# Three reorderings in a transformer tower: query stream and keys, residual and scores, bias passes and turned logits

### What is the reference?

```python
# first attention: gated, squared-ReLU kernel
base = silu(x @ Wbase + bbase)
q = rope(base * q_w + q_b); k = rope(base * k_w + k_b)
kernel = square(relu(q @ k.T / mpe + bias))
out = u * (kernel @ v) @ Wo + bo
# last attention
x = nodes @ W
out = softmax(x @ nodes.T / sqrt(64)) @ nodes
# last expert layer: top-1 of 8, computed densely
H = gelu(x @ W1 + b1)
probs = softmax(H @ Wg + bg); assign = argmax(probs)
out = sum over e of where(assign == e, probs[:, e] * (H @ Wd[e] + bd[e]), 0)
# behind every layer: h = layernorm(h + out)
```

### What was edited?

It makes three edits in TensorE's stream and one in DVE's. In the first attention DVE multiplies the first query part ahead of the sum that makes the keys, TensorE waits for the keys only in front of the products that read them, and five fillers stand where seven stood. In the last attention the residual's matmuls stand behind the scores, and eight fillers follow where ten did. In the last stage the bias passes of tiles 1 and 2 stand in front of the matmuls that turn the logits back, and both halves of tile 0 stand behind these.

```diff
             pe.wait_ge(S["silu_base"], 2)
-            idle(4, G)
-            pe.wait_ge(S["k_ready"], 1)
-            idle(3, G)
+            idle(5, G)
             pe.wait_ge(S["rope_tab"], 5)
             for n, part in enumerate((QP, QS)):
                 pe.wait_ge(S["q_ready"], n + 1)
...
                        by_parity[:, a], start=(n == 0), stop=False, skip_group_check=True)
+                pe.wait_ge(S["k_ready"], 1)
                 for b in range(IMAGES):
...
             last.then_inc(S["h3_t"], 1)
-            residual("ident")
             pe.wait_ge(S["third_in"], 1)
             for h in range(2):
...
                 last.then_inc(S["s3_done"], 1)
-            idle(10, ZB)
+            residual("ident")
+            idle(8, ZB)
             pe.wait_ge(S["third_in"], 2)
...
             logits_T(1).then_inc(S["logits3_T"], 1)
-            pe.wait_ge(S["wd_c"], 2)
-            part(0, 0)
+            bias(1)
+            bias(2)
             pe.wait_ge(S["turned3_in"], 1)
...
                 .then_inc(S["logits"], 1)
+            pe.wait_ge(S["wd_c"], 2)
+            part(0, 0)
             part(0, 1).then_inc(S["y3_done"], 1)
             for q in range(1, FT):
                 for a, b in pieces3(q):
                     if q == FT - 2 and a > 0:
                         pe.wait_ge(S["exp_in"], 4)
-                    bias(q, a, b)
+                    if q > 2:
+                        bias(q, a, b)
                     part(q, 0, a, b)
                     part(q, 1, a, b).then_inc(S["y3_done"], 1)
...
             link(dve.tensor_tensor(imgs(KS), imgs(B2), each_image(RT[:, 1, :]), ALU.mult))
-            dve.tensor_tensor(KF[:, :], KP[:, :], KS[:, :], ALU.add).then_inc(S["k_ready"], 1)
             dve.wait_ge(S["rope_in"], 1)
             dve.tensor_tensor(imgs(QP), imgs(QP), tab_c, ALU.mult).then_inc(S["q_ready"], 1)
+            dve.tensor_tensor(KF[:, :], KP[:, :], KS[:, :], ALU.add).then_inc(S["k_ready"], 1)
             dve.wait_ge(S["rope_in"], 2)
             dve.tensor_tensor(imgs(QS), imgs(QS), tab_s, ALU.mult).then_inc(S["q_ready"], 1)
```

### What did one profiled run look like?

How to read it: one execution, slowest core, us unless ns; L and a number is a source line. 1 busy time by engine, 2 the same in 40 slices (tenths; PEclk the granted TensorE clock), 3 DMA queues, 4 the chain that set the end, 5 groups by cost and what they waited for, 6 DMA issues and landing times.

```text
span 144.8 us, 2995 instructions
## 1 busy us (share of the span) xinstructions
PE 131.2 (91%) x1159; PEld 71.3 (49%) x1159; DVE 94.7 (65%) x301; ACT 66.1 (46%) x142; POOL 44.4 (31%) x99
## 2 busy tenths in 40 slices
PE   6999999989998987899989869998999999999960
PEld 2445466658963533444553324663443565554640
DVE  6506747799943395766778999629467577306991
ACT  3564970557601101791442015365860564568252
POOL 8819887588820000045000034000592000000000
PEclk9999999999999999999999999999999999999999
DMA  5999993000000000000010000000000000000001
GB/s 149 342 404 368 227 365 137 0 5 0 5 0 0 0 5 0 2 0 0 17 49 0 0 2 5 0 5 0 0 0 0 0 5 0 0 5 0 2 0 41
DMA packets 3830, 7.74 MB, mean 53 GB/s; under 512 B 1596, under 2 KB 1820, under 8 KB 3816
## 3 DMA queue, kind: packets, MB, share of 16 engines
q1 hardware_dynamic: 3504, 7.44, 15.6%
q10 hardware_dynamic: 312, 0.11, 0.3%
HBM read 7.18 MB, written 0.15 MB: 51 GB/s over the span
## 4 chain that ended last, share of the span: by engine, by line
PE 67%; DVE 24%; ACT 5%; issue 3%; DVEq 0%; ACTq 0%
PE ps L474 12%; PE ps L535 5%; PE ps L521 4%; PE ps L481 4%; PE ps L489 4%; DVE scores L1553 3%; PE ps L649 3%; DVE residual L1674 3%; DVE patch_sb L1666 2%; PE ps L702 2%; PE ps L606 2%; PE ps L638 2%; PE ps L694 2%; PE ps L503 2%; DVE scores_rest L1574 2%
## 5 line engine op out<-in xcount | busy, mean ns | idle before, releaser
L474 PE MATMUL ps<-idle_operand 128*128 128x512 bf16 x123 | 34.1, 393 | 3.2 <-DVE scores L1553 1.6
L1038 ACT ACT_TABLE_LOAD x16 | 20.5, 1283 | 0.3
L474 PEld LDWEIGHTS ps<-idle_operand 128*128 128x128 bf16 x123 | 10.4, 102 | 16.9 <-issue 3.2
L1026 ACT ACTIVATE squares<-ps 128x288 f32<-128x288 f32 x7 | 2.9, 411 | 23.0 <-PE ps L793 8.4
L381 POOL CAST combine_parts_T<-combine_parts_T 64x288 f32<-64x288 bf16 x2 | 0.8, 418 | 36.7 <-DVE combine_parts_T L1288 36.7
L1260 DVE COPY centred<-ps 128x288 f32<-128x288 f32 x7 | 3.2, 457 | 11.4 <-ACT squares L1026 11.4
L1340 DVE TENSOR_TENSOR hidden_gated<-hidden,ps 128x576 f32<-128x576 f32 x12 | 8.4, 750 | 2.9 <-PE ps L529 2.9
L977 PE MATMUL ps<-weights_sb,hidden 128*128 128x256 f32 (+2 forms) x28 | 9.8, 473 | 0.0
L1046 ACT ACTIVATE hidden<-ps,weights_sb 128x576 f32<-128x576 f32 x12 | 8.6, 739 | 2.4 <-PE ps L521 2.0
L1553 DVE TENSOR_REDUCE scores<-ps 128x32 f32<-128x512 f32 (+1 forms) x13 | 7.7, 654 | 0.7 <-PE ps L845 0.7
L446 POOL TENSOR_TENSOR patch_sb<-scores,top 128x288 f32<-128x288 f32 (+1 forms) x2 | 1.6, 783 | 18.2 <-DVE top L1562 18.1
(11 more groups left out here) (346 smaller groups left out, 277.0 us busy)
## 6 DMA issues: line engine op xcount, KB each, us to landing
patch_sb<-patches SPq DMA_DIRECT2D x6, 288.0 KB, 4.9
weights_sb<-weights SPq DMA_DIRECT2D x1, 717.0 KB, 13.8
weights_sb<-weights SPq DMA_DIRECT2D x1, 689.0 KB, 12.5
weights_sb<-weights SPq DMA_DIRECT2D x1, 640.0 KB, 6.7
weights_sb<-weights SPq DMA_DIRECT2D x1, 532.0 KB, 7.6
weights_sb<-weights SPq DMA_DIRECT2D x1, 512.0 KB, 10.5
weights_sb<-weights SPq DMA_DIRECT2D x1, 394.0 KB, 11.3
selectors<-sels SPq DMA_DIRECT2D x1, 384.0 KB, 10.1
```

Source lines behind the costliest of these rows:

```text
L474: mm(PS[:, bank, :], idle_in[:, 0:P], idle_in[:, :], start=True, stop=True)
L1038: act.activation(warm[:, tables[0]:tables[0] + 1], warm[:, 0:1], func)
```

### What were the times without the change?

| what | value |
|---|---|
| time, median of 3 runs | 146.3 us (146.13 to 147.36) |
| the profiled execution's own time | 146.58 us |
| its span | 144.8 us |
| TensorE matmuls busy (fillers included) | 131.2 us, 91% |
| DVE busy | 94.7 us, 65% |
| ACT busy | 66.1 us, 46% |
| chain that ended last | PE 67%, DVE 24%, ACT 5%, issue 3% |
| granted TensorE clock | 9 (90% or more) in each of 40 slices |

### Did it help?

Change in run time: -0.6%.

The changed kernel takes 0.994 of the time before (95% interval 0.9925 to 0.9956): medians of 145.96 and 146.6 us over 22 runs each, 0.64 us apart; by the ratio, 0.88 us with an interval from 0.65 to 1.10. It is faster, by less than 1%. Taken of the 146.3 us that the forecast started from, the ratio gives 145.4 us.

A forecast was written before the change was run, and what follows sets the result against it. It took waits between engines to bound the kernel: where the change acts, one engine always waits for another. Gains of 0.6 + 0.5 + 0.2 = 1.3 us on 146.3 us; it predicted 144.9 us, range 144.3 to 145.9.

The forecast's parts named there:

- Last attention, forecast 0.5 us: Last attention: the residual's 0.49 us leave the chain for time that ten fillers occupied, two of which go; gain 0.5 us.
- First attention, forecast 0.6 us: First attention: with the first query stream done earlier, only the second pair has to follow 19.04 us; gain 0.6 us.
- The step that failed: First attention: only the second pair, 0.49 + 0.56 us, follows the query product ready at 19.04 us, ending about 20.2.
- three multiplies in either order: First attention: three DVE multiplies still run back to back, so the second query product is ready at 19.04 us either way.
- Last stage, forecast 0.2 us: Last stage: logits start 0.4 us earlier, DVE then waits about 0.2 us at the third token tile; gain 0.2 us.
- Both terms: Last stage: logits 0.4 us earlier through the bias passes, and about 0.2 us of DVE waiting at the third token tile.
- The feared fall of TensorE's clock: Ahead of the first scores: fewer fillers lower the clock, costing about 3 us net, 149 us; slower by over 1% 0.04.

### Why the forecast had the right places and too large a sum

The change makes the kernel 0.6% faster (ratio 0.994, interval 0.9925 to 0.9956). The main cause is that two pieces of TensorE work left the chain that sets the end. In the last attention the residual no longer stands ahead of the scores (0.47 us by the trace). In the first attention the first query part's products run earlier and are out of the way when DVE has the second part ready: its products start 0.06 us behind that multiply, where they stood 0.54 us behind it before (19.04 to 19.58 us), and 0.40 us of this is gained. The third edit, in the last stage, adds 0.12 us. The forecast was 0.6 + 0.5 + 0.2 = 1.3 us (its 144.9 us is 1.4 us below 146.3); the three stages measure 0.99 us. The 145.4 us that the ratio gives lies inside its range of 144.3 to 145.9.

1. **Last attention, forecast 0.5 us: right.** The residual's 0.49 us on the chain went into time that fillers had taken. With this edit alone the kernel took 0.9972 of the time before (0.9947 to 0.9997), and the stage fell from 11.12 to 10.64 us. With seven fillers in place of eight the transposes began no sooner (3.02 us behind the scores both times), so the softmax sets them, and the cut from ten to eight was enough.

2. **First attention, forecast 0.6 us: the mechanism was right, the size was not; 0.40 us.** The step that failed is the length put behind the second query product, which was said to be ready at 19.04 us: 1.05 us, the sum of two rows of the chain of waits, which gives 20.09 and was put at about 20.2. These rows count each group only from the end of the one before it. When TensorE has to wait for its operand, the whole distance counts, from the pair's start to the start of the residual behind it: 1.16 us in the timeline before,

```profile
19.58 0.67 PE L734 MATMUL ps<-qs,rope_tables 128*36 128x288 f32 x4
20.07 0.73 PE L738 MATMUL ps<-qs,k_rot 128*36 128x36 f32 x32
20.74 0.75 PE L503 MATMUL ps<-h,consts_sb 128*128 128x288 f32 x2
```

and 0.06 us from the end of the multiply to the first matmul. So 19.04 + 0.06 + 1.16 = 20.26 us could be had, 0.48 us before 20.74. The forecast also said that three multiplies in either order are ready at the same time. They were 0.07 us later, since the first one now waited for two semaphores. With the wait for the key products moved behind that multiply the stage took 6.49 us where the kernel before took 6.97, the 0.48 us. That the chain names five fillers at this place means nothing: with four of them the stage still took 6.56 us.

3. **Last stage, forecast 0.2 us: right in kind, 0.12 us here.** Bias passes of TensorE moved ahead let the logits come sooner, by 0.51 us and not 0.4, and the third token tile took 0.30 us of it back and not 0.2: with this edit alone DVE stood idle for TensorE in front of that tile (0.17 us) and the stage gained 0.21 us. Both terms were 0.1 us too small and cancel, which is luck. In the whole change a thing that the forecast left out lies on top: DVE stands still for 0.40 us between the second tile's product and its sum. It hides part of the wait for TensorE, and costs the change 0.09 us net (16.06 us for 15.97).

4. **The gap comes from the first attention's edit, through the number of DVE's instructions.** In the edit, the first query multiply waits for two semaphores, so DVE's stream holds one wait more from there on (38 wait instructions in the trace for 37). Put alone on the kernel before, one wait on a count already reached produced the gap at the same instruction, 0.40 us long, 119 us later; the last stage went from 16.18 to 16.53 us. With the second wait moved and the number of waits as before, the gap was gone from the changed kernel and the last stage took 15.97 us. All four traces with the extra wait have the gap, the four without it don't. Where it stands, the last stage of the old order loses 0.35 us, so the first attention's edit alone gained 0.41 us and lost nearly all of it (ratio 0.9981, 0.9957 to 1.0006).

What the gap is, beyond that, stays open, but the traces hold a sign that it belongs to the supply of instructions. Their DMA records have one 8 KB transfer of instructions near this place, and in all eight traces it starts 1.06 to 1.10 us behind the start of the 319th instruction that is recorded on DVE. In the four kernels with the extra wait, the 319th is the short wait (0.02 us) behind the second tile's product, and the gap follows it. In the other four it is that tile's sum, which runs 0.75 us, so a stall of 0.40 us behind its start would not show. Then the extra wait would uncover a stall and not make it; no run tests this, nor an added instruction that is not a wait.

The Trainium skill, page "Runtime: NRT & Kernel Launch", section "Instruction fetch mechanics", says that an engine's instructions are refilled in blocks of 256 while it runs and that crossing a block is mostly hidden. A gap whose place goes by the count of instructions agrees with that, and 0.40 us would then be a crossing that is not hidden; but no run here shows that the 319th instruction is where a block ends.

5. **The feared fall of TensorE's clock did not come.** The forecast's way to a slower kernel was that with fewer fillers this clock falls ahead of the first scores. With five fillers for seven, and with four, the granted clock was 1.00 from 13.5 to 24 us, so no run shows the 3 us that such a fall was said to cost.

The runs alone would not have told these parts from each other: the intervals of the single edits are about 0.5% wide, and the last stage's is 0.9972 to 1.0022. The distances inside the traces repeat to about 0.05 us from kernel to kernel where nothing was changed: from the first attention's residual to the last attention's first matmul they are 94.24 to 94.32 us in seven of eight traces.

### What carries over to other kernels?

When an edit makes a group of matmuls wait for an operand that it used to find ready, take its length from start to start in the timeline, and not from the chain of waits, whose rows leave out what overlaps with the group before. A row of fillers on the chain may only be padding in front of a later wait: one filler less tells. An "issue" row on an engine that has all it needs can come from an edit far ahead that added a single instruction; here a second wait on one instruction was enough, so a new order is best written without one.

### What was not expected of the hardware?

- With one wait more in DVE's stream, a stall of 0.40 us shows 117 to 119 us later. It is there in all four traces that have this wait (0.40 us in each) and in none of the other four.
- A DVE multiply behind two waits started 0.85 us after the start of the multiply ahead of it (16.94 to 17.79 us), and 0.78 us with one wait (16.08 to 16.86 us).
- The start of the real work varies by 0.9 us between traces (13.64 to 14.54 us to the first projection), more than any of the three edits gains.
